# Four graph layers on one core: finishing of a layer and projection of the next as one unrolled stage, first weight applied to x before the scatter

### What does this kernel compute?

```python
# layer 0: weighted sum over edges, then a linear map
agg = segment_sum(edge_val[:, None] * x[edge_col], edge_row, N); x = LN(x + agg @ W.T + b)
# layer 1: two attention passes (4 heads, 1 head) over the edges and 625 self-loops
h = relu(LN(gat(x, W1, 4 heads)) * ln_g + ln_b); x = LN(x + gat(h, W2, 1 head))
# layer 2: 8 heads of 64, then an output product and elu
x = LN(x + elu(attend(x @ W) @ Wo + bo))
# layer 3: 8 heads of 32, the attention score takes an encoding of 3 edge features
x = LN(x + attend_with_edges(x @ W.T, edge_attr) + bias)
# attend: e = leaky_relu(s_src[src] + s_dst[dst]); softmax of e over the edges of one dst;
#         out[dst] = sum of softmax * h[src]
```

### Which lines change?

It adds a projection of x to the edge stage, lets the scatter read that instead of x, starts the first partial sum from x plus the bias instead of zero, and replaces `first_layer_nodes`, `project`, `loop_layer_nodes` and `out_project_nodes` by one function `between`, fully unrolled, that goes through the blocks by groups. The scale and shift of the affine norm move to ScalarE, the products for the attention columns join those of the weight, and `last_layer_nodes` works by groups too.

```diff
 # edge_phase
                     @block.scalar
-                        for k in range(ACCS):
+                        act.dma_start(sums[0][DUMP:DUMP + P, :], zero[:, 0:D]).then_inc(zeroed.sem, 16)
+                        for k in range(1, ACCS):
...
+                        for n in range(NB + 1):
+                            if n < NB:
+                                copy_in(n)       # x_t <- psum
+                            if n >= 1:
+                                rows_out(n - 1)  # xw <- psum
+                        for g in range(NB // G):
+                            act.wait_ge(x_based.sem, x_based.at(g + 1))   # POOL: x + b0
+                            act.dma_start(sums[0][g * G * P:(g + 1) * G * P, :].rearrange("(n p) d -> p n d", p=P),
+                                          x[:, g * G:(g + 1) * G, :]).then_inc(zeroed.sem, 16)
                     @block.tensor
+                        for n in range(NB + 1):
+                            if n < NB:
+                                turn_x(n)
+                            if n >= 1:
+                                project_x(n - 1)
+                            if n == 5:
+                                pe.wait_ge(counted.sem, counted.at(1))
+                                PE.matmul(psum[:, 0, 0:NB], ones[:, :], cnt[:, :], ...)
+                        pe.wait_ge(xw_made.sem, xw_made.at(NB))
                         pe.wait_ge(tiled.sem, tiled.at(1))
 # scatter_phase
-                                                x[:, bass.ds(blk[j], 1), :].rearrange("p o d -> p (o d)"),
+                                                xw[:, bass.ds(blk[j], 1), :].rearrange("p o d -> p (o d)"),
 # in place of first_layer_nodes, project, loop_layer_nodes, out_project_nodes
+        def inverse_root_by_pool(step, a, b):
+            step(POOL.tensor_scalar(r, var, EPS, None, ALU.add))
+            step(POOL.tensor_scalar(whole, whole, -0.5, float(0x5f3759df), ALU.mult, ALU.add))
+            for again in (True, True, False):
+                step(POOL.tensor_tensor(u, r, r, ALU.mult))
...                                             # six chained operations in each round
+        def between(prev, L, ed_tab, parts_2):
+            SETS = 3
+            groups = bounds((1,) + (2,) * 12 if OUT else (1, 2, 3, 4, 5, 5, 5))
...
+                    @block.gpsimd
+                        if FIRST:
+                            for n in range(NB):
+                                pool.wait_ge(slot_in[i].sem, slot_in[i].at(16 * ACCS * (n // SETS + 1)))
+                                POOL.tensor_tensor(part[:, i, 0:2, :], part[:, i, 0:2, :], part[:, i, 2:4, :], ALU.add)
+                        if LOOPED:
+                            for g, (a, b) in enumerate(groups):   # rows * own weight, + bias
...
+                        if OUT:
+                            for n in range(NB + 2):
+                                if n < NB:
+                                    POOL.tensor_tensor(m_sb ..., acc ..., inv ..., ALU.mult)
+                                for a, b in groups:
+                                    if b == n - 1:
+                                        pool.wait_ge(varied.sem, varied.at(b))
+                                        inverse_root_by_pool(step, a, b).then_inc(rooted.sem, 1)
+                    @block.vector
+                        if OUT:
+                            for i in range(NB + 7):
+                                if i < NB:
+                                    clip(i)
+                                if 1 <= i <= NB:
+                                    add_exp(i - 1)
+                                    moments(step, x, i - 1, i, bn).then_inc(varied.sem, 1)
+                                for g, (a, b) in enumerate(groups):
+                                    if b == i - 1:
+                                        norm(g, a, b)
+                                if 7 <= i:
+                                    part_rows(i - 7)
+                        else:
+                            for g, (a, b) in enumerate(groups):
+                                if FIRST:
+                                    for n in range(a, b):
+                                        dve.wait_ge(halved.sem, halved.at(n + 1))
+                                        V.tensor_tensor(x[:, n, :], part[:, n % SETS, 0, :], part[:, n % SETS, 1, :], ALU.add)
+                                else:             # acc * inv, + own rows, + x if residual
...
+                                moments(step, rows, a, b, bn).then_inc(varied.sem, 1)
+                                if g == 0:
+                                    attention_columns()
+                                norm(g, a, b)     # waits for rooted, five small operations, normalise in place
+                    @block.tensor
+                        if OUT:
+                            for i in range(NB + 6):
+                                if i < NB:
+                                    turn_m(i)
+                                if 1 <= i <= NB:
+                                    project_m(i - 1)
+                                if 5 <= i < NB + 5:
+                                    turn(i - 5)
+                                if 6 <= i:
+                                    project(i - 6)
+                        else:
+                            for a, b in groups:
+                                for n in range(a, b):
+                                    turn(n)
+                                    if n > a:
+                                        project(n - 1)
+                                project(b - 1)
+                    @block.scalar
+                            for g, (a, b) in enumerate(groups):
+                                if FIRST:
+                                    for n in range(a + SETS, min(b + SETS, NB)):
+                                        load_sums(act, n, (2, 3))   # waits until DVE has added block n - 3
+                                act.wait_ge(varied.sem, varied.at(g + 1))
+                                root_of(a, b).then_inc(rooted.sem, 1)
+                                for n in range(a, b):
+                                    copy_in(n)
+                                    if n > a:
+                                        rows_out(n - 1)
+                                rows_out(b - 1)
 # last_layer_nodes
+            groups = bounds((2, 4, 5, 5, 5, 3, 1))
...
+                            moments(step, x, a, b, bn).then_inc(varied.sem, 1)
+                            if g >= 1:
+                                norm(g - 1)
 # the calls
-        first_layer_nodes()
-        attention_layer(gat_a, lambda n: row(x, n), False)
-        loop_layer_nodes(gat_a, residual=False)
-        attention_layer(gat_b, lambda n: row(node_rows, n), True)
-        loop_layer_nodes(gat_b, residual=True)
-        attention_layer(gat_8, lambda n: row(x, n), False)
-        out_project_nodes(gat_8)
-        attention_layer(gat_e, lambda n: row(x, n), False)
+        attention_layer(None, gat_a)
+        attention_layer(gat_a, gat_b)
+        attention_layer(gat_b, gat_8)
+        attention_layer(gat_8, gat_e)
         last_layer_nodes(gat_e)
```

More of the change, by code:

```diff
@@ L200, in gnn_kernel @@
         root_t = sb("root_t", [P, NB])
+        root_v = sb("root_v", [P, NB])
+        eps_col = sb("eps_col", [P, 1])
         att = sb("att", [P, NB, 2 * HW])
@@ L610, in _, with copy_in @@
                         act.dma_start(x[0:LAST, NB - 1, :], t["x"][(NB - 1) * P:N_NODES, :]).then_inc(x_in.sem, 16)
+                        act.dma_start(sums[0][DUMP:DUMP + P, :], zero[:, 0:D]).then_inc(zeroed.sem, 16)
+                        for k in range(1, ACCS):
+                            for half in sums[k].rearrange("(h p r) d -> h p (r d)", h=2, p=P):
+                                act.dma_start(half, zero[:, :]).then_inc(zeroed.sem, 16)
+                        def copy_in(n):
+                            act.wait_ge(x_turned.sem, x_turned.at(n + 1))
+                            if n >= 2:
+                                act.wait_ge(x_sent.sem, x_sent.at(n - 1))
+                            A.copy(x_t[:, n % 2, :], psum[:, 5 + n % 2, 0:D]).then_inc(x_copied.sem, 1)
@@ new lines, in project_x @@
+                        def project_x(n):
+                            pe.wait_ge(x_copied.sem, x_copied.at(n + 1))
+                            if n >= 2:
+                                pe.wait_ge(xw_made.sem, xw_made.at(n - 1))
+                            for c in range(KC):
+                                ins = PE.matmul(psum[:, 3 + n % 2, 0:D], x_t[:, n % 2, c * P:(c + 1) * P], w_sb[:, c, :],
+                                                start=c == 0, stop=c == KC - 1)
+                            ins.then_inc(x_sent.sem, 1)
@@ L638, in row_stats @@
[L638 to L654, removed]
-            step(ins)
-            step(V.tensor_copy(group(stats, g), mv[:, :, :]))
```

(175 more changed lines are left out.)

583 lines of the change are left out of this document (242 added, 341 removed).

### What does the profiler show before the change?

One profiled execution on the slowest core, in us unless ns is written; L12 is line 12 of the kernel. 1 busy time (PEld: TensorE's weight loads), 2 busy tenths in 40 slices (PEclk: granted clock), 3 DMA queues, 4 the chain that ended last, 5 costly groups with the idle time before them and its releaser, 6 DMA issues. The chain is left out here.

```text
span 4134.7 us, 58975 instructions
## 1 busy us (share of the span) xinstructions
PE 2670.5 (65%) x11768; PEld 1737.6 (42%) x11769; DVE 2917.2 (71%) x8787; ACT 538.9 (13%) x1337; POOL 2420.1 (59%) x2213
## 2 busy tenths in 40 slices
PE   1566555558355656545655557888888767777773
PEld 1444444447233333423333234444445644444441
DVE  6555555523366768645666848999997679999997
ACT  0222222211000000100000020000001222222220
POOL 1888888850677774077777517666660065555541
PEclk8777777779678888667787778999999779999996
DMA  6999999963556653155555328777770054554551
GB/s 239 174 175 176 171 172 171 176 131 106 160 179 186 188 181 82 38 174 181 179 186 173 60 89 278 251 248 244 244 220 11 32 153 141 151 148 145 145 124 41
DMA packets 342698, 653.61 MB, mean 158 GB/s; under 512 B 67767, under 2 KB 189475, under 8 KB 341410
## 3 DMA queue, kind: packets, MB, share of 16 engines
q0 software_dynamic: 153600, 335.68, 35.7%
q1 hardware_dynamic: 184572, 298.48, 22.8%
q10 hardware_dynamic: 4294, 16.83, 1.0%
HBM read 519.60 MB, written 132.35 MB: 158 GB/s over the span
## 5 line engine op out<-in xcount | busy, mean ns | idle before, releaser
L1485 DVE TENSOR_TENSOR acc<-acc,psum 128x264 f32 (+2 forms) x1664 | 807.3, 485 | 41.1 <-PE psum L1391 29.9
L734 POOL DMA_INDIRECT sums<-acc,index x416 | 647.6, 1557 | 154.6 <-issue 113.5
L1263 POOL DMA_INDIRECT gat_e_got<-table,src_u x416 | 399.1, 959 | 286.1 <-PE psum L1391 193.3
L1391 PE MATMUL psum<-gat_got,gat_hot 128*128 128x512 f32 (+1 forms) x1664 | 522.5, 439 | 61.2 <-DVE gat_got L1463 49.9
L1263 POOL DMA_INDIRECT gat_b_got<-table,src_u x416 | 411.7, 990 | 227.5 <-POOLq L968 101.0
L1263 POOL DMA_INDIRECT gat_got<-table,src_u x416 | 429.5, 1032 | 191.2 <-issue 103.3
L1263 POOL DMA_INDIRECT gat_a_got<-table,src_u x416 | 407.3, 979 | 134.2 <-issue 92.0
L1391 PE MATMUL psum<-gat_b_got,gat_b_hot 128*128 128x258 f32 x832 | 306.7, 476 | 205.3 <-DVE gat_b_got L1463 198.4
L1391 PE MATMUL psum<-gat_a_got,gat_a_hot 128*128 128x264 f32 x832 | 309.2, 482 | 188.1 <-DVE gat_a_got L1463 183.1
L1391 PEld LDWEIGHTS psum<-gat_got,gat_hot 128*128 128x128 f32 x1664 | 286.5, 194 | 304.6 <-issue 219.0
L795 PE MATMUL psum<-equal,hot_w 128*128 128x128 f32 x832 | 181.4, 386 | 322.0 <-DVE hot_w L758 322.0
(11 more groups left out here) (467 smaller groups left out, 4789.0 us busy)
## 6 DMA issues: line engine op xcount, KB each, us to landing
ids_rows<-src_ids SPq DMA_DIRECT2D x104, 256.0 KB
hot_tab<-ones_d SPq DMA_DIRECT2D x104, 256.0 KB
gat_a_hot<-hot_tab SPq DMA_DIRECT2D x52, 512.0 KB
gat_b_hot<-hot_tab SPq DMA_DIRECT2D x52, 512.0 KB
gat_hot<-hot_tab SPq DMA_DIRECT2D x52, 512.0 KB
gat_e_hot<-hot_tab SPq DMA_DIRECT2D x52, 512.0 KB
sums<-zero ACTq DMA_DIRECT2D x8, 1664.0 KB, 18.5
dst_r<-dst_rows SPq DMA_DIRECT2D x104, 128.0 KB
```

What stands on the lines that cost most here:

```text
L734: pool.indirect_dma_start(sums[j], bass.IndirectOffsetOnAxis(ap=index[:, s, j:j + 1], axis=0), val[:, s, j * D:(j + 1) * D], None, compute ...
L1263: pool.indirect_dma_start(got[:, tile % RING, :], None, table[C], bass.IndirectOffsetOnAxis(ap=src_u[:, tile:tile + 1], axis=0),).then_inc ...
L1391: ins = PE.matmul(sums_of(s)[:, cut], hot_of(tile), got[:, tile % RING, cut], start=True, stop=True)
L1485: V.tensor_tensor(sums, sums, sums_of(tile % SLOTS)[:, 0:R], ALU.add).then_inc(ran.sem, 1)
```

### How long did it take before?

| what | value |
|---|---|
| time, median of 3 runs | 4131.36 us (4131.03 to 4141.98) |
| the profiled execution's own time | 4136.5 us |
| its span | 4134.7 us |
| busy: PE, DVE, ACT, POOL | 2670.5, 2917.2, 538.9, 2420.1 us |
| mean granted TensorE clock | 0.824 |
| DMA | 653.61 MB, mean 158 GB/s |

### Faster or slower?

The kernel now needs 1.1% less time.

| what | before | after |
|---|---|---|
| time, median | 4131.19 us (4128.76 to 4141.98, 4 runs) | 4088.89 us (4082.94 to 4090.64, 4 runs) |
| ratio after to before | | 0.989, 95% interval 0.987 to 0.991 |
| span of the profiled execution | 4134.7 us | 4088.8 us |
| busy PE, DVE, ACT, POOL | 2670.5, 2917.2, 538.9, 2420.1 us | 2594.4, 2874.6, 560.6, 2522.6 us |
| mean granted TensorE clock | 0.824 | 0.812 |

The account below looks back on a forecast made before the run. The five node stages, 677 us in all, were taken to lie wholly on the path, with engines overlapping by groups. Terms -51 -51 -43 -42 +1 +15 = -171 gave about 3962 us, range 3910 to 4020.

Parts of the forecast that it names:

- the merged stage between the 8-head layer and the last one: Fourth node stage, 182 us: about 4.3 us of PE per block, 25 blocks plus a fill of seven give 140 us (-42).
- The stage behind the scatter: First node stage: PE's 368 transposing matmuls go, but ScalarE's in-order loads couple groups; 156 to about 105 us (-51).
- The stage to the 8-head layer: Third node stage, 138 us: DVE (72 us) and PE (60) overlap by groups, giving 95 us (-43).
- The stage between the first two attention passes: Second node stage, 136 us: DVE (90 us) and PE (55) overlap by groups, giving 85 us (-51).
- by groups the engines overlap: Second and third node stages: DVE and PE, busy one after the other before, overlap by groups; -51 and -43 us.
- The last stage: Node stage after the last edge pass, 65 us: no gain, 46 us of DVE stay, seven root chains instead of one (+1).
- The projection of x ahead of the scatter: Edge stage: 39 us of added PE work, 1.55 us per block; the last transposes wait behind it; taken as +15 us.
- The strongest counter-story: Hand-overs of some 33 groups run serially, stretches cost their engines' sum, plus 80 and 40 us: 4250 us; slower given 0.04.

### Why was the prediction wrong?

The forecast was 3962 us; measured were 4088.89 us. The direction was right, the size four times too large.

**The main cause: the merged stage between the 8-head layer and the last one runs its engines in turn.** The forecast gave this stage -42 us, from TensorE's 4.3 us per block plus a fill of seven blocks. It became 47.3 us longer, and this one term holds 89 of the 127 us missed. The step that failed was to take the pace of the stage from the busiest engine alone, as if all others overlapped with it. Pool computes the inverse root of each pair of blocks in 20 chained operations, 5.8 us, which the sum left out, and it does so before it scales the next two blocks. TensorE needs the scaled blocks to make the products, and VectorE needs two products to close the statistics that Pool's next root waits for. So every part of the circle counts in full: 17.1 us for a pair, against twice 4.3 us of TensorE.

Three runs show it. With the root two blocks later in all engines' order and the same work, the kernel took 4000.72 us, 88 us less, and the stage shrank from 229 to 137 us (182 in the kernel before). With two of three rounds of the root left out and the order kept, the kernel took 4047.90 us, 41 us less. With the two old stages put back in this place alone it took 4040.84 us, 48 us less.

The forecast's 140 us for this stage could thus be had with the same work in another order. TensorE's work was sized well: with the root later it was busy 101 us for 25 blocks, 4.1 us each. That 137 came out so near 140 is in part luck, as Pool then sets the pace, with 9.1 us of root and scaling for a pair.

TensorE's slow clock follows from the waiting and makes each turn somewhat longer. A granted clock of 1.00 is 2.4 GHz and 0.50 is 1.2 GHz; in this stage the mean was 0.71. TensorE stood 7.6 us before each pair and then ran the first output product in 3.62 us at 0.50; the second, right behind it, took 1.89 us, with 0.95 around it. With the root later the stage's granted clock was 0.87. The Trainium skill, "TensorE: Matmul & The Clock Gate", "What's actually happening", says that the default state is throttled and activity releases it; the trace agrees.

**The stage behind the scatter: -51 forecast, -32.8 measured.** The sum named the right coupling, ScalarE issuing half of the loads in order behind its copies, and priced it too low. With three buffers for the partial sums a group of five blocks takes 21.7 us, since its last loads are issued only when ScalarE is through with the group before. With six buffers a group takes about 15.3 us, the stretch 116.7 instead of 132.4 us (165.2 before, so -48.5 of the -51), and the kernel 4069.16 us, 20 us less.

**The stage to the 8-head layer: -43 forecast, -22.7 measured.** Two things are read from the trace and were not tried on their own, so this term stays open. The root of a group stands behind the copies of the group before in ScalarE's queue, and VectorE waits up to 5.5 us for it, 20.8 us in six waits. And in the first groups VectorE's operations are held by Pool's: a root step on two columns took 2.72 us where the median is 0.165 us.

**The stage between the first two attention passes** was forecast at -51 and brought -46.1; there the step "by groups the engines overlap" held. **The last stage** was forecast at +1 and brought -3.0.

**The projection of x ahead of the scatter: +15 forecast, +11.8 measured, for the wrong reason.** The transposes of sources, destinations and weights, which started at 58.61 us before, were to wait behind the projection on TensorE. (The forecast called them the last of the stage; four more stood at 81.15 us, behind VectorE too.) The projection ended at 54.9 us, with 1.08 us per block where 1.55 had been counted. The transposes stood until 70.0 us behind VectorE, whose first copy began 1.7 us later than before and took 10.18 instead of 0.43 us beside Pool's five additions of the bias to x. With those additions left out the copy took 0.43 us and the transposes came at 60.05 us. The first scatter came only 5 us earlier, since the seven DMA issues of SyncE that follow took 8.2 instead of 3.5 us, and the kernel took 4081.74 us. The near hit of this term was luck.

The strongest counter-story said that the hand-overs of all groups run one after another, at 80 us for some 33 groups and 40 us for x, so that the kernel takes 4250 us. The merged stages have 34 groups, and the last stage 7 more. The story fits the fourth stage, which became longer; the other four became shorter, and the stage with the projection of x grew by 11.8 us, not 40.

### What carries over to other kernels?

When stages are merged into a pipeline over blocks, do not stop at busy time per engine. Follow one block through all queues, each of which runs in order, and see whether an engine waits for a late result before it issues early work for the next block. If it does, the time per block is the sum around the circle. Moving the late step back in every queue can open the circle with the same work: two blocks later gave back 88 us here. The sign in a profile was a stage that grew while no engine in it was busy for more than 55% of the time, with about one long wait per group on TensorE, VectorE and Pool.

### What did the runs show of the hardware?

VectorE operations were held by Pool's for whole instructions. A VectorE copy of 128x512, 0.43 us without Pool beside it, began during the second of five additions of 128x1280 that Pool ran back to back (about 2.9 us each). It took 10.18 us and ended 0.3 us after the last of them, so it came in between none of them. In a later stage of the same kernel VectorE is let in after one addition, as the timeline of VectorE and Pool shows, where the root step L700 and the norm L734 end just behind Pool's L1054 and L1051:

```profile
2285.81 2.34 POOL L1054 TENSOR_TENSOR acc<-acc,to_gat_bias 128x1024 f32<-128x1024 f32 x1
...
2286.16 2.00 DVE L700 TENSOR_TENSOR rstd<-rstd,root_t 128x1 f32<-128x1 f32 x1
2288.11 2.32 POOL L1051 TENSOR_TENSOR acc<-acc,to_gat_own_w 128x1280 f32<-128x1280 f32 x1
2288.20 2.38 DVE L734 TENSOR_SCALAR x<-x,stats,rstd 128x256 f32<-128x256 f32 x1
```

The Trainium skill, "SBUF — State Buffer", "SBUF: two separate sides", says that VectorE and GpSimd share one pair of ports as an exclusive lock held for the whole instruction. The trace agrees for the 2.00 and 2.38 us above; the 10.18 us went over several instructions of Pool, and what decides that stays open. Statistics (`bn_stats`) were not held: one took 0.43 us beside an addition of Pool, as it does elsewhere.

Without Pool's additions, DMA issues of SyncE took 1.3 to 1.8 us instead of about 0.5 us each while ScalarE's five stores (5 x 128 x 256 x 4 bytes = 655 KB each) were under way. In the kernel with the additions the same issues came after the stores and took about 0.5 us. That the stores are the reason was not tried on its own.
